# An audio tower on eight cores: tokens in four column groups, a reordered state-space part and last attention, and GpSimd's weight product in parts

### What does this kernel compute?

```python
h = tok(x, w, bias, mask)                 # x [64, 5000]; h[b, e, :] = x[b] @ (w[e] * mask) + bias[e], 16 tokens a row
h = h + attn0(ln(h)); h = h + moe0(ln(h))         # two-axis attention; 8 experts
h = h + attn1(ln(h)); h = h + moe1(ln(h))         # gated memory mixture; 9 experts
h = h + attn2(ln(h)); h = h + conv_moe2(ln(h))    # Mamba scan, then causal attention; 10 experts
h = h + attn3(ln(h)); h = h + moe3(ln(h))         # below; 18 experts
# Mamba: h_t = exp(dt A) h_{t-1} + dt B_t x_t; y_t = <h_t, C_t> + D x_t; times silu(z)
# attn3: x += conv(x); q = ln(x Wq), k = ln(mlp(x)) (unit length a head), v; a memory a head, over 16 tokens, with
#   decay alpha_t and step eta_t: it decays, forgets along k_t and learns v_t, and is read by q_t
```

### What does the change do?

- Tokens: every chunk of 128 rows is multiplied token by token, each token in its own column group (four 32x128 matmuls instead of one 32x512), so that a token's sum stands in one place. The remainder and the bias (`base`) are added by a matmul during the stream. The moments and the normalization of the first attention read the bank. The last six chunks come singly, not the last three.
- Unread matmuls stand in TensorE's waits of the stream, from piece 12 on.
- GpSimd's product `wconv` (128x1024) in eight parts, each behind one expert's second matmuls.
- State-space part: the diagonal of B in quarters, dt's matmuls earlier, D as a matmul, of the eight quarter products with C GpSimd makes five and VectorE three (four each before), a sign folded into the softmax.
- Last attention: the pairwise decay from one matmul of block sums and broadcast products on VectorE; reciprocals and scales moved between engines; three squarings and the eighth power applied to the queries' side, instead of four levels.

```diff
     def tok_pe(pe, o):
...
-                    j = (c0 + k) % 4
-                    last = mm(PS[32 * j:32 * j + 32, tok_bank(g) * 512:tok_bank(g) * 512 + 512], tokx[:, c0 + k, :],
-                              big(s * SLOT + k * ET * D, ET * D), c0 + k < 4, c0 + k >= GC - 4, tile_position=(0, 32 * j))
+                    for el in range(ET):
+                        last = mm(PS[32 * el:32 * el + 32, tok_bank(g) * 512:tok_bank(g) * 512 + D], tokx[:, c0 + k, :],
+                                  big(s * SLOT + k * ET * D + el * D, D), c0 + k == 0, c0 + k == GC - 1, tile_position=(0, 32 * el))
...
+                if u >= 12 and 1 < u - first_piece[g] < (8 if g == GROUPS - 1 else CHUNKS * GC):
+                    keep_warm(2, bank(tok_bank(g + 1), 0, 128))
...
-        pieces[-1:] = [(GROUPS - 1, c, 1) for c in range(GC - CHUNKS, GC)]
+        pieces[-2:] = [(GROUPS - 1, c, 1) for c in range(GC - 2 * CHUNKS, GC)]
...
-        def a0_h_dve(dve, o, g):
-            r = grows(g)
-            dve.wait_ge(*done("a0_turn", g + 1))
-            o.step(V.tensor_tensor(hN[r, :], PS[r, 6 * 512:6 * 512 + 128], W("tok_bias")[r, :], ALU.add))
-            moments(o, hN[r, :], stat[r, 0:6], stat[r, 6:8], "a0_var")
+        def a0_var_dve(dve, o, g):
+            dve.wait_ge(*done("tok_used", first_piece[g + 1]))
+            moments(o, bank(tok_bank(g), 0, D), stat[:, 0:6], stat[:, 6:8], "a0_var")
...
         def a2_prep_pool(pool, o):
             pool.wait_ge(*done("pack3", 64))
-            pool.wait_ge(*done("logits", 2))
-            o.tell_step(Q.tensor_tensor(wconv[:, :, :, :], ...), "a2_wconv")
+            for x in range(8):
+                c, d = x // 4, x % 4
+                pool.wait_ge(*done("ffn_down", FIRST[1] + x + 1))
+                last = Q.tensor_tensor(wconv[:, c, d, :], W("a2_cw", x * 128, (x + 1) * 128), W("a2_in", c * 128, (c + 1) * 128),
+                                       ALU.mult)
+            o.tell_step(last, "a2_wconv")
...
         def a2_dve(dve, o):
-            o.tell(V.tensor_tensor(diag.rearrange("p (s n) -> p s n", n=P), ...), "a2_diag")
+            o.tell(diagonal(0), "a2_diag")
+            o.tell(diagonal(1), "a2_diag")
             dve.wait_ge(*done("a2_l"))
             o.tell_step(V.scalar_tensor_tensor(out=c2(dt), ...), "a2_dt_ready")
             dve.wait_ge(*done("a2_xc", 2))
             o.tell(V.tensor_tensor(dtx, dt, xcv, ALU.mult), "a2_dtx")
+            o.tell(diagonal(2), "a2_diag2")
...
-                for q in (2 * c, 2 * c + 1):
+                for q in ((0, 1), (3,))[c]:
                     dve.wait_ge(*done("a2_scan", 4 * c + q + 1))
                     o.tell(V.tensor_tensor(quarter(dB[c], q), quarter(dA[c], q), bank(q), ALU.mult), "a2_hc")
...
-                o.step(V.scalar_tensor_tensor(out=half(ym, c), in0=half(xcv, c), scalar=W("a2_d", c, c + 1), ...
-                o.tell(V.tensor_tensor(half(ym, c), half(ym, c), half(zg, c), ALU.mult), "a2_ym")
+                o.tell(V.tensor_tensor(half(ym, c), bank(c, 0, 128), half(zg, c), ALU.mult), "a2_ym")
...
         def a3_pe(pe, o):
...
-            for x in range(2):
-                for b in range(4):
-                    mm(bank(x, b * 128, (b + 1) * 128), la3[:, 0, 2 * b + x:2 * b + x + 1].to_broadcast([128, 128]), W("strict01"),
-                       True, False)
-                    last = mm(bank(x, b * 128, (b + 1) * 128), ident16[:, :], mask16[:, :], False, True)
-                o.tell(last, "a3_cex")
+            pe.wait_ge(*done("a3_las"))
+            o.tell(mm(bank(7, 256, 384), W("after01"), las), "a3_after")
...
-            for lv in range(LEVELS):
-                for x in range(2):
-                    level(x, lv)
+            turn(0)
+            pe.wait_ge(*done("a3_hsilu"))
+            o.tell(mm(bank(4), sh3, W("a3_h1"), False, True), "a3_v")
+            square(0, 0)
+            turn(1)
+            pe.wait_ge(*done("a3_qT"))
+            by_heads(1, 7, qT, "a3_gq1")
+            pe.wait_ge(*done("a3_u0", 1))
+            pe.wait_ge(*done("a3_u1", 1))
+            by_heads(0, 4, qT, "a3_gq0")
+            square(1, 0)
+            for lv in range(1, SQUARINGS):
+                for x in range(2):
+                    square(x, lv)
+            for x in range(2):
+                pe.wait_ge(*done(f"a3_n{x}", 2 * SQUARINGS))
+                pe.wait_ge(*done(f"a3_p{x}"))
+                for b in range(4):
+                    last = mm(bank(5 + x, b * 128, (b + 1) * 128), nu3[x][:, b, 0:128], tile(pt[x], b))
+                o.tell(last, f"a3_p8{x}")
...
         def a3_dve(dve, o):
-            dve.wait_ge(*done("ln_xT", 5))
+            dve.wait_ge(*done("ln_turned", 6))
...
+            o.step(V.tensor_tensor(fb, fac.unsqueeze(2).to_broadcast([128, H, T]), before8(), ALU.mult))
+            dve.wait_ge(*done("a3_e"))
+            o.step(V.tensor_tensor(dec, ec, fb, ALU.mult))
+            def spread(x_):
+                return V.tensor_tensor(blocks(full[x_]), same4(), dec4(x_), ALU.mult)
```

More of the change, by code:

```diff
@@ L260, in tok_dve @@
                     o.tell(V.tensor_tensor(W("rem_w"), W("rem_w"), W("rem_m"), ALU.mult), "rem_masked")
+                if u == 12:
+                    dve.wait_ge(*done("rem_sum"))
+                    o.tell(V.tensor_tensor(base[:, :], bank(6, 0, 128), W("tok_bias"), ALU.add), "base")
                 if g:
@@ L334, in build, with ex_of @@
         Ex = [WP[4][:, 520 + 1024 * k:1544 + 1024 * k] for k in range(2)]
+        Ex_last = Ex + [big(4096 + 1024 * k, 1024) for k in range(2)]
+        def ex_of(g, cc):
+            return Ex_last[cc] if g == GROUPS - 1 else Ex[cc % 2]
         qmask = WP[4][:, 2568:3592]
@@ L337, in build @@
         half0 = WP[4][:, 3848:4104]
-        tokh = WP[4][:, 4104:4616]
+        tokh = WP[4][:, 4104:4232]
         xtd = WP[4][:, 4616:5128]
-        fexp, ctxf, num0, den0 = (WP[4][:, 5128 + 128 * k:5256 + 128 * k] for k in range(4))
+        fexp, ctxf, num0 = (WP[4][:, 5128 + 128 * k:5256 + 128 * k] for k in range(3))
+        den0 = sb("den0", [128, 128])[:, :]
         def xt_of(g):
@@ L354, in a0_turn_pe @@
             pe.wait_ge(*done("tok_half", g + 1))
[L355 to L362, removed]
+            pe.wait_ge(*done("a0_xall", g + 1))
+            o.tell(mm(PS[grows(g), 6 * 512:6 * 512 + 128], W("gath"), tokh, tile_position=(0, 32 * g)), "a0_turn")
         def a0_xt_pe(pe, o, g):
             pe.wait_ge(*done("a0_xn", g + 1))
-            o.tell(mm(bank(6, 128, 160), xN[grows(g), :], W("ident")[grows(g), grows(g)], tile_position=(32 * g, 0)), "a0_xt")
+            o.tell(mm(bank(6, 128, 160), xN[:, :], W("gath")), "a0_xt")
         def a0_natb_pe(pe):
@@ L450, in a0_pe @@
             a0_weigh_pe(pe, o, g, 3)
-            keep_warm(2, bank(4, 0, 128))
+            keep_warm(2, bank(5, 0, 128))
             a0_pick_pe(pe, o, g)
@@ L1174, in a2_pe @@
         def a2_pe(pe, o):
+            for c in range(2):
+                mm(bank(5 + c, 0, 128), W("a2_dtb", c * 128, (c + 1) * 128), ones1[:, :], True, False)
             pe.wait_ge(*done("a2_wconv"))
@@ L1191, in a2_pe @@
             o.tell(last, "a2_c4")
-            for c in range(2):
-                last = mm(bank(5, 0, STATES), half(xcv, c), W("a2_xp", c * 40 + 8, c * 40 + 8 + STATES), c == 0, c == 1)
-            o.tell(last, "a2_bT")
-            for c in range(2):
-                mm(bank(6 + c, 0, 128), W("a2_dtb", c * 128, (c + 1) * 128), ones1[:, :], True, False)
             pe.wait_ge(*done("a2_dtl"))
             for c in range(2):
-                last = mm(bank(6 + c, 0, 128), W("a2_dtw", c * 128, (c + 1) * 128), dtl, False, True)
+                last = mm(bank(5 + c, 0, 128), W("a2_dtw", c * 128, (c + 1) * 128), dtl, False, True)
             o.tell(last, "a2_dt")
+            for c in range(2):
+                last = mm(bank(7, 0, STATES), half(xcv, c), W("a2_xp", c * 40 + 8, c * 40 + 8 + STATES), c == 0, c == 1)
+            o.tell(last, "a2_bT")
             pe.wait_ge(*done("a2_cm"))
@@ L1216, in a2_pe @@
                         pe.wait_ge(*done("a2_turned", q + 1))
+                    if c == 0 and q == 3:
+                        pe.wait_ge(*done("a2_diag3"))
                     if c:
@@ L1268, in weigh @@
                 return Q.tensor_tensor(quarter(dB[c], q), quarter(dA[c], q), quarter(Cs, q), ALU.mult)
-            o.step(weigh(0, 2, 1))
-            o.step(weigh(0, 3, 2))
-            o.tell(Q.tensor_tensor(quarter(dB[0], 2), quarter(dB[0], 2), quarter(dB[0], 3), ALU.add), "a2_hp")
+            o.tell(weigh(0, 2, 1), "a2_hp")
+            o.tell(weigh(0, 3, 2), "a2_hp")
             o.tell(weigh(1, 0, 3), "a2_hp")
             o.tell(weigh(1, 1, 4), "a2_hp")
+            o.tell(weigh(1, 2, 4), "a2_hp")
         def a2_act(act, o):
+            for c in range(2):
+                last = A.activation(diagD[:, c, :], W("ident"), ACT.Copy, scale=W("a2_d", c, c + 1))
+            o.tell(last, "a2_diagD")
             for c in range(2):
```

(120 more changed lines are left out.)

300 lines of the change are left out of this document (139 added, 161 removed), and 26 rows, old and new, of tables (LINES, l3).

### What does the profiler show before the change?

One profiled execution on the slowest core, in us unless ns is written; L12 is line 12 of the kernel. 1 busy time (PEld: TensorE's weight loads), 2 busy tenths in 40 slices (PEclk: granted clock), 3 DMA queues, 4 the chain that ended last, 5 costly groups with the idle time before them and its releaser, 6 DMA issues.

```text
span 368.1 us, 5704 instructions; the slowest of 8 cores (362.1 to 368.1 us)
## 1 busy us (share of the span) xinstructions
PE 299.6 (81%) x2149; PEld 210.6 (57%) x2149; DVE 221.9 (60%) x476; ACT 146.9 (40%) x412; POOL 17.6 (5%) x32
## 2 busy tenths in 40 slices
PE   0335665987796799789988789999988899989997
PEld 0000022233132236379977777688988688979997
DVE  0354879778878884346876745944886573236121
ACT  2000013321421442427464246915793445337553
POOL 2000000000000000030001000610000001000000
PEclk9965699699699899999999999999999969999999
DMA  8999999999999999975991392000168300003881
GB/s 211 314 344 313 349 345 342 338 337 323 337 335 343 340 340 332 315 272 162 313 317 44 96 284 93 0 2 2 43 193 240 100 0 2 0 2 108 276 265 47
DMA packets 16301, 77.45 MB, mean 210 GB/s; under 512 B 1809, under 2 KB 2321, under 8 KB 15378
## 3 DMA queue, kind: packets, MB, share of 16 engines
q1 hardware_dynamic: 16274, 77.09, 64.4%
HBM read 77.02 MB, written 0.07 MB: 209 GB/s over the span
## 4 chain that ended last, share of the span: by engine, by line
PE 47%; DMA 27%; DVE 14%; ACT 8%; issue 3%; POOL 0%; SPq 0%; DVEq 0%; ACTq 0%
PE banks L179 46%; DMA big<-tok_w 24%; DVE big L257 5%; DMA wslot<-ffn 3%; ACT big L1294 2%; ACT big L728 2%; DVE big L1322 1%; ACT weights L483 1%; DVE eg L1094 1%; ACT big L1302 1%; DVE stat L296 0%; POOL big L1268 0%; PE banks L326 0%; SPq L223 0%; DVE xT L309 0%
## 5 line engine op out<-in xcount | busy, mean ns | idle before, releaser
L257 DVE TENSOR_TENSOR big<-big,weights 128x1536 f32<-128x1536 f32 (+1 forms) x54 | 90.8, 1697 | 39.2 <-DMA big<-tok_w 38.5
L179 PE MATMUL banks<-big,side 128*32 128x512 f32 (+1 forms) x330 | 65.6, 688 | 47.2 <-DVE big L257 47.1
L179 PE MATMUL banks<-weights 128*128 128x128 f32 (+6 forms) x556 | 74.5, 363 | 2.7 <-ACT weights L483 2.3
L179 PEld LDWEIGHTS banks<-weights 128*128 128x128 f32 (+2 forms) x556 | 52.2, 170 | 32.2 <-issue 28.9
L179 PEld LDWEIGHTS banks<-big,side 128*32 128x32 f32 x330 | 10.8, 116 | 81.6 <-DVE big L257 66.5
L179 PE MATMUL banks<-wslot,hid 128*128 128x128 f32 x324 | 42.8, 276 | 0.9 <-DVE zN L760 0.5
L179 PE MATMUL banks<-xT,wslot 128*128 128x128 f32 x280 | 37.9, 280 | 4.2 <-DVE hid L746 2.3
L179 PEld LDWEIGHTS banks<-wslot,hid 128*128 128x128 f32 x324 | 39.3, 192 | 1.4 <-DVE hid L746 0.6
L179 PEld LDWEIGHTS banks<-xT,wslot 128*128 128x128 f32 x280 | 33.8, 192 | 6.1 <-DVE hid L746 2.8
L179 PE MATMUL banks<-big 128*128 128x128 f32 (+5 forms) x182 | 28.1, 317 | 0.8 <-DVE big L1017 0.4
L179 PEld LDWEIGHTS banks<-big 128*128 128x128 f32 (+2 forms) x182 | 22.7, 185 | 5.3 <-issue 2.8
(11 more groups left out here) (365 smaller groups left out, 332.9 us busy)
## 6 DMA issues: line engine op xcount, KB each, us to landing
big<-tok_w SPq DMA_DIRECT2D x51, 768.0 KB, 15.4
wslot<-ffn SPq DMA_DIRECT2D x36, 512.0 KB, 5.7
weights<-pack SPq DMA_DIRECT2D x3, 1193.5 KB, 22.5
wslot<-ffn SPq DMA_DIRECT2D x9, 384.0 KB, 8.8
weights<-pack SPq DMA_DIRECT2D x1, 2934.5 KB, 16.6
weights<-tok_m SPq DMA_DIRECT2D x1, 1728.0 KB, 15.9
weights<-pack SPq DMA_DIRECT2D x1, 1194.0 KB, 10.4
weights<-pack SPq DMA_DIRECT2D x1, 1116.0 KB, 11.9
```

The costliest lines, as they stand in the source:

```text
L179: return nc.tensor.matmul(o, l, r, start=start, stop=stop, skip_group_check=True, **kw)
L257: o.tell(V.tensor_tensor(w, w, m.unsqueeze(2).to_broadcast([128, n, ET, D]), ALU.mult), "tok_masked")
```

### How fast was the old version?

| | us |
|---|---|
| time, median of 3 (lowest, highest) | 371.19 (369.52, 372.62) |
| the profiled execution, its own time | 369.94 |
| span of its slowest core (all: 362.1 to 368.1) | 368.1 |
| PE, PEld, DVE, ACT, POOL busy | 299.6, 210.6, 221.9, 146.9, 17.6 |
| granted TensorE clock of the cores | 0.935 to 0.976 |
| chain that ended last: PE, DMA, DVE, ACT | 47%, 27%, 14%, 8% |
| DMA share of the windows 20-139, 220-250, 286-328 us | 0.99-1.01, 0.11, 0.05 |

### Faster or slower?

New time over old: 0.990, so faster.

The changed kernel took 366.93 us (median of 6 runs, 365.79 the lowest), the one before 371.38 us in the same series: ratio 0.990 (95% interval 0.987 to 0.993). It is faster, but by about 4 us where 12 were forecast, and the time lies outside the range.

A forecast was written before the change was run, and what follows sets the result against it. The prediction had the weight stream set the pace until about 136 us, then the order of work in each core's dependent chain. 371.2 - 2.5 - 1.6 - 2.2 - 5.5 = 359.4 us; predicted 359.5, range 355.5 to 364.5 us.

The forecast's parts named there:

- the stream's end as given: Weight stream: sets the pace until about 136 us with the DMA engines full; the change leaves its bytes almost unchanged.
- The token tail: From the last product to xN: moments read the bank and a multiply piece comes in thirds; 2.5 us saved.
- the copy, the gather and the add leave the path: Token tail, after the last product: the moments read the bank directly, saving about 2.1 us.
- The forecast 0.6 us from single pieces: Token tail: the multiply queue's next to last piece comes in thirds, saving up to 0.6 us more.
- GpSimd's product: Product in eight parts, each behind an expert: frees 1.7 us, slows a few later operations; 1.6 us taken.
- State-space part: Half the diagonal before dt, less work at the end, less one more state sum on TensorE: 2.2 us saved.
- "0.9 us" by an earlier dt: State-space part: only half the 2.28 us diagonal stands before dt, with dt's matmuls earlier; 0.9 us saved.
- one quarter product instead of two, and D in the matmuls: End of the state-space part: one quarter product fewer saves 0.6 us, D in the matmuls 0.7 us.
- the extra sum: State-space part: one more state sum on TensorE, deducted from the savings without a stated size.
- Last attention: Decay by one matmul and VectorE products, squarings earlier, convolution reading the bank (0.6 us): 5.5 us saved.
- the first squaring starts some 5 us earlier: Last attention: decay matmuls and masks, 299.0 to 303.4 us, no longer delay the key products; some 5 us gained.
- The forecast way to the other side: Last attention: lost TensorE clock halves the 17.9 us stretch's rate, GpSimd delays VectorE's scans; 372 us, no separate chance given.

### Why was the prediction wrong?

**The main cause** is that the stream of the weights ended later, most of all on the slowest core: with both edits of the stream undone the kernel's ratio to the one before falls from 0.990 to 0.977, 4.8 us. The prediction took the stream's end as given: DMA engines full until about 136 us, the bytes nearly the same. That step failed. The change left the bytes alone but lengthened TensorE's list inside the stream (two unread matmuls behind each of 29 pieces, 0.64 us at the full clock, of the 2.3 us in which a piece arrives) and made the last six of 56 pieces single ones, of 128 rows instead of 384. Each of these occupies one of eight slots with a third of the bytes, and is issued only when the piece eight before it is used. The forecast gave the unread matmuls no price at all. Where TensorE fell behind, the queue of loads drained: the DMA share of 130-140 us fell from 0.99-1.02 to 0.57-0.94, and VectorE's last product with the mask ended at 141.2 us in the median and 146.0 us on the latest core, for 139.6 and 140.4. With three single pieces instead of six the kernel took 363.1 us (0.983 of the kernel before in its series), without the unread matmuls 362.2 us (0.978), without both 361.7 us (0.977), and as changed 366.9 us (0.990). With twice the unread matmuls it took 368.1 us (0.997), with the last product at 143.9 us in the median. The single pieces put alone into the old kernel cost 0.35%. It is the two together, as the cores with the lowest clock in 120-130 us show: with both, TensorE's last token matmul ended at 146.5 us (clock 0.61) and, in the changed kernel with one state sum left out, its stream untouched, at 147.7 us (0.50); with three single pieces at 143.4 us (0.55), without the unread matmuls at 142.9 us (0.50). The ratios of the changed kernel and of the one with three single pieces come from two series and touch at the edge of their intervals (0.987 to 0.993, 0.976 to 0.989); the traces, not the totals alone, carry this.

**The core that counts.** The forecast took one core's trace for all. Through the last attention the median core gained 7.0 us, the latest only 4.8 (329.5 to 324.7), since the late stream strikes the cores whose clock happens to be low: 0.61 and 0.74 in 120-130 us on the two worst.

**The token tail, forecast 2.5 us.** Between the last product and the end of the first attention 3.9 us went in the median (22.2 to 18.3), 3.0 us on cores at the full clock (21.2 to 18.3). The step "the copy, the gather and the add leave the path", forecast at 2.1 us, held: from the end of the product to `xN` 4.0 us before, 1.7 after. The forecast did not have the rest: from the first to the fourth exponential 4.6 became 4.0 us (which edit gave this was not tried), and four of the eight cores had lost clock in this stage before, for 1.4 to 2.5 us each, and none does now; luck, as far as the forecast goes. The forecast 0.6 us from single pieces never came: the stream's end got later.

**GpSimd's product, forecast 1.6 us.** Right: VectorE's operation went from 2.05 to 0.23 us, the second experts from 19.8 to 18.0 us.

**State-space part, forecast 2.2 us.** 0.1 us came. The step "0.9 us" by an earlier dt failed: the diagonal's input was moved behind dt's matmuls, so that its first two quarters still ended just ahead of dt's operation (it starts 7.4 us into the part, before 7.5). The step "one quarter product instead of two, and D in the matmuls" took work from VectorE that TensorE had to do: 7.3 us for seven state sums became 7.8 us (236.22 to 244.05) for eight sums and D, and in both kernels they stand without a gap behind the products before them. With one sum left out the part took 29.96 us, 0.82 less: TensorE's queue was its limit. The forecast named the extra sum, but its parts add up to 2.5 us and it took 2.2, so that it put the sum at 0.3 us; a sum takes 0.94.

**Last attention, forecast 5.5 us.** 2.0 us came on the median core, 4.6 against the core whose rows the forecast used (41.6 us). The mechanism was right: the decay matmuls went, and the first level starts earlier. The step "the first squaring starts some 5 us earlier" had the wrong size, read off a core that had lost clock there (0.83 up to the first level); it started the levels after 19.9 us, five others after 17.3. At the full clock the gain is 2.45 us, not 5, and 0.5 us of it is lost behind, where the fewer but wider levels and the eighth power take 22.2 us for 21.7.

**The forecast way to the other side**, a clock lost by sparser matmuls in the last attention, did not come: its clock is 1.00 on all cores, better than before.

By size, from 359.5 to 366.9 us: 4.8 us from the stream (the ratio went from 0.990 to 0.977 with both its edits undone), 2.1 from the state-space part, 3.5 from the last attention on the median core, less 1.4 more than forecast from the token tail. That is 9.0 us where 7.4 are missing; the sum does not close, as medians of stages do not add up to the latest core, and the rest is not assigned.

Not settled: the state-space part took 30.8 us in all kernels made from the changed one with six single pieces and all sums, and 30.5 with three; with six, a copy on VectorE waits 0.84 us where it waits 0.49, without anything in the profile that holds it.

### What carries over to other kernels?

A prefetch window that counts pieces shrinks in bytes when the pieces do: before splitting the last loads, ask how late the consumer may be with the big piece whose slot the last small one needs. Fill TensorE with unread matmuls only where its list has room, and compare per-piece time with the arrival of the data at the lower clock, not at the full one. Read a stage's cost on all cores before taking it from the slowest, whose rows may show a lost clock rather than the work.

### What did the runs show of the hardware?

- Unread matmuls in the stream raised the granted clock (80-100 us, mean of eight cores: 0.68 without, 0.86 with two a piece, 1.00 with four), and the time rose with it: 362.2, 366.9, 368.1 us (0.978, 0.990, 0.997 of the kernel before). The page "TensorE: Matmul & The Clock Gate" of the Trainium skill, in "What's actually happening", ties the clock to how busy TensorE has been; the trace agrees. Here the clock bought with work on a full engine cost more than it gave.
- A three-chunk piece took 0.86 us as twelve 32x128 matmuls in four column groups and 1.06 us as three 32x512 ones in three groups at the full clock, 1.51 and 1.93 us at half: four times the instructions were no loss.
- A VectorE operation on 128x2 elements took 2.05 us beside GpSimd's 2.35 us product and 0.23 us without it, while one on 128x1 elements took 0.15 us beside the same product; eight products of 0.46 us behind the experts cost nothing that shows.
